# Narrower moving operands in two products of the inner recurrence: 64 and 32 columns in place of 128

**Profile.** How to read it: one execution, slowest core, us unless ns; L and a number is a source line. 1 busy time by engine, 2 the same in 40 slices (tenths; PEclk the granted TensorE clock), 3 DMA queues, 4 the chain that set the end, 5 groups by cost and what they waited for, 6 DMA issues and landing times. The chain is left out here.

```text
span 2557.3 us, 33878 instructions
## 1 busy us (share of the span) xinstructions
PE 2422.7 (95%) x13480; PEld 1543.9 (60%) x13480; DVE 1923.2 (75%) x2512; ACT 1038.7 (41%) x1469; POOL 86.7 (3%) x72
## 2 busy tenths in 40 slices
PE   5999999999998999999999999999979999979797
PEld 4666666666665444444444444444457898868686
DVE  3788888888887988888888888888873677672566
ACT  3333333333333555555555555555522333323321
POOL 0100100100000300000000000000010000000000
PEclk9999999999998999999999999999989999989898
DMA  3223323223223222222222222222120000031200
GB/s 127 92 106 110 117 89 118 107 102 109 107 107 138 73 89 74 87 77 86 81 84 83 84 79 87 80 83 84 60 81 1 1 1 1 1 149 41 91 1 17
DMA packets 104413, 198.56 MB, mean 78 GB/s; under 512 B 9792, under 2 KB 22080, under 8 KB 103232
## 3 DMA queue, kind: packets, MB, share of 16 engines
q1 hardware_dynamic: 104256, 196.40, 21.6%
HBM read 119.56 MB, written 76.81 MB: 77 GB/s over the span
## 5 line engine op out<-in xcount | busy, mean ns | idle before, releaser
L514 DVE TENSOR_TENSOR sums<-sums,probs 128x1024 f32<-128x1024 f32 x496 | 609.9, 1230 | 167.1 <-ACT probs L553 159.1
L305 DVE TENSOR_REDUCE maxima<-sc 128x2 f32<-128x1024 f32 x512 | 603.2, 1222 | 160.8 <-PE sc L372 160.8
L553 ACT ACTIVATE probs<-sc 128x1024 f32<-128x1024 f32 x512 | 512.6, 1022 | 460.1 <-PE sc L581 460.0
L593 PE MATMUL po<-probs,v 128*64 128x512 f32 x2048 | 497.7, 607 | 0.0
L578 PE MATMUL sc<-q,k_hi 64*128 64x512 f32 x2048 | 434.0, 420 | 18.0 <-DVE k_lo L488 18.0
L578 PEld LDWEIGHTS sc<-q,k_hi 64*128 64x128 f32 x2048 | 193.6, 186 | 259.0 <-issue 100.6
L346 PE MATMUL work<-ctxT,wk 128*128 128x512 f32 x1152 | 301.0, 406 | 8.2 <-POOL ctxT L295 8.2
L357 PE MATMUL work<-wv,ctxT 128*128 128x512 f32 x1152 | 300.1, 405 | 0.0
L593 PEld LDWEIGHTS po<-probs,v 128*64 128x64 f32 x2048 | 124.8, 136 | 243.9 <-issue 169.6
L346 PEld LDWEIGHTS work<-ctxT,wk 128*128 128x128 f32 x1152 | 207.5, 189 | 94.2 <-issue 46.2
L357 PEld LDWEIGHTS work<-wv,ctxT 128*128 128x128 f32 x1152 | 207.3, 189 | 85.8 <-issue 46.5
(11 more groups left out here) (249 smaller groups left out, 2344.4 us busy)
## 6 DMA issues: line engine op xcount, KB each, us to landing
keys<-k_out SPq DMA_DIRECT2D x128, 256.0 KB, 2.0
values<-v_out SPq DMA_DIRECT2D x32, 1024.0 KB, 4.3
k_raw<-keys SPq DMA_DIRECT2D x128, 256.0 KB, 2.6
v<-values SPq DMA_DIRECT2D x128, 256.0 KB, 2.4
ctx_raw<-in_ctx SPq DMA_DIRECT2D x16, 768.0 KB, 4.7
w_raw<-in_L_attn_w SPq DMA_DIRECT2D x8, 1024.0 KB, 6.1
w_chunk<-in_L_ffn_w_gate SPq DMA_DIRECT2D x16, 176.0 KB, 2.7
quantised_gate<-w_chunk SPq DMA_DIRECT2D x16, 176.0 KB, 1.8
```

The lines of the kernel that those rows point to most:

```text
L305: dve.tensor_reduce(t.maxima[:, j, qt, :, g], sc[:, m % 2], AX.X, ALU.max).then_inc(sc_free, 1)
L514: dve.tensor_tensor(s, s, probs[:, i % PS], ALU.add).then_inc(sum_dve, 1)
L553: act.activation(probs[:, i % PS], sc[:, i % 2], ACT.Exp, scale=SCALE).then_inc(p_done, 1)
L593: mm = pe.matmul(po[heads_of(h), g % 2, :], v[:, pair % VS, kt, heads_of(h)], probs[:, i % PS, h, :], start=(n == 0), stop=(n == PER - 1))
```

**Timings so far.**

- time, median of 3 runs: 2557.83 us (2557.66 to 2558.14)
- the profiled execution: 2559.08 us, its span 2557.3 us
- mean granted clock of TensorE: 0.978
- PE (matmul) busy: 2422.7 us, 95%
- PEld (weight load) busy: 1543.9 us, 60%
- DVE busy: 1923.2 us, 75%
- ACT busy: 1038.7 us, 41%

**Reference program.**

```python
def step(W, qkv_t):
    q_t, k_t, v_t = qkv_t
    out_t = jnp.einsum('bhij,bhj->bhi', W, q_t)
    err = jnp.einsum('bhij,bhj->bhi', W, k_t) - v_t
    W = W - eff_lr * jnp.einsum('bhi,bhj->bhij', err, k_t)
    return (W, out_t)
W0 = jnp.zeros((B, H, D, D), x.dtype)
_, outs = jax.lax.scan(step, W0, (qT, kT, vT))
out = jnp.moveaxis(outs, 0, 1).reshape(B, T, C)
return out @ wo.T
```

**Change tried.** The value product moves only the head's own 64 columns of `t.vk`, not these and the next head's 64. The product inside the chunk moves only the head's own 32 columns of `u`, not the 128 of its group of four heads. The stationary operands (`y`, `gm`: 128x128) and the number of matmuls stay as they are. The padding head of `t.vk` and the memset that zeroed it go, and VectorE reads the head's own columns at offset 0 of each 128 instead of at offset h * 32.

```diff
-        eta_done, pad_done = sem("eta_done"), sem("pad_done")
+        eta_done = sem("eta_done")
...
-            dve.memset(t.vk[:, :, TH, :], 0.0).then_inc(pad_done, 1)
...
-                        mm = pe.matmul(lo[:, f, h * P:(h + 1) * P], y[:, f, h * P:(h + 1) * P],
-                                       t.vk[:, tok, n:n + 2, :].rearrange("p h d -> p (h d)"), start=True, stop=True)
+                        mm = pe.matmul(lo[:, f, h * P:h * P + 2 * TD], y[:, f, h * P:(h + 1) * P], t.vk[:, tok, n, :],
+                                       start=True, stop=True)
...
-                        mm = pe.matmul(lo[:, f, h * P:(h + 1) * P], gm[:, f, h * P:(h + 1) * P],
-                                       u[:, f * P:(f + 1) * P], start=True, stop=True)
+                        mm = pe.matmul(lo[:, f, h * P:h * P + TD], gm[:, f, h * P:(h + 1) * P],
+                                       u[:, f * P + h * TD:f * P + (h + 1) * TD], start=True, stop=True)
...
-                    own = bass.AP(lo[:, f, 0:TD].tensor, lo[:, f, 0:TD].offset, [list(lo[:, f, 0:TD].ap[0]), [P + TD, HF], [1, TD]])
-                    dve.tensor_tensor(t.o_ttt[:, tok, f * P:(f + 1) * P].rearrange("p (h d) -> p h d", h=HF), own,
+                    dve.tensor_tensor(t.o_ttt[:, tok, f * P:(f + 1) * P].rearrange("p (h d) -> p h d", h=HF), four(lo[:, f, :])[:, :, 0:TD],
                                       o1[:, f * P:(f + 1) * P].rearrange("p (h d) -> p h d", h=HF), ALU.add)\
                        .then_inc(S_["in_out"], 1)
...
-            t.vk = sb("vk", [P, TT, TH + 1, 2 * TD])
+            t.vk = sb("vk", [P, TT, TH, 2 * TD])
```

**Predicted.** The prediction took TensorE's two products to be on the path, paced by weight loads. Gains of 0.5 us at their ends and 1.3 us from closer loads made about -1.8 us: 2556.0 us, range 2548 to 2558.5.

**Outcome.** The kernel needs nearly the same time, 0.17% more.

| | before | after |
|---|---|---|
| time, median | 2557.05 us (2555.96 to 2561.26, 22 runs) | 2560.73 us (2557.74 to 2569.19, 22 runs) |
| ratio | | 1.0017, 95% interval 1.0011 to 1.0024 |
| profiled execution, its span | 2559.08, 2557.3 us | 2564.13, 2562.4 us |
| mean granted clock | 0.978 | 0.977 |

The kernel became slower by 0.17%, some 4 us. For the experiments the kernel before was timed 27 times more, median 2557.88 us; one of these executions took 4673.63 us and isn't in the ratios.

What follows compares the result with a forecast made beforehand.

Steps and rivals of the forecast that it cites:

- both products are on the path: Value product and product inside the chunk: no TensorE idle time before either; together 7.4 us of a round, 29.6 of four.
- the weight loads keep the pace: Both products: loading 128 stationary columns keeps a record near 0.11 us however few columns move, hiding most of the cut.
- the rival with the other pace: Both products: moving columns pace records, loads hide in full; up to 18.6 us saved, about 2543 us; no separate chance given.
- The gain at the ends: Last matmul of each product: fewer columns shorten it by roughly 50 and 80 ns, 0.13 us a round, 0.5 in all.
- The further 1.3 us: Records of both products: if loads alone run closer by 5 ns, 256 records give 1.3 us more.
- The removed memset and the new offset: Padding memset and the sum's new read offset: they lie where nothing is gained, so no term in the sum.
- The clock: TensorE behind the thinner stretches: a lower granted clock, the only way seen to over 0.2% slower; chance 0.04, no term.

**Why the prediction was wrong.**

**The main cause.** The change made the kernel 0.17% slower (2560.73 us against 2557.05, ratio 1.0017, 95% interval 1.0011 to 1.0024) because TensorE's granted clock falls from 2.4 to 1.2 GHz behind the narrowed products. In the profiled execution it fell three times in the recurrence, behind the value product of the first round and behind the product inside the chunk of the first and the second. The stage grew from 290.5 to 297.7 us, measured from its first product to the start of the last record of the product inside the chunk. The whole profiled execution grew by less, 5.05 us, since after began the recurrence 2.0 us earlier than the one of before, a difference of the stages ahead of it. Before and after, the clock is low at the start of the recurrence; the kernel before has no fall in it after that. With the new layout of the result but products as wide as before there was none either, and the time was that of before (ratio 0.9999). With the two products cut further, to 16 and 8 columns, which leaves most of their results out, there was a fall behind each of the eight products, the stage took 306.7 us and the kernel 2574.15 us, 0.70% more than before.

**That both products are on the path: right.** The prediction held that TensorE has no idle time ahead of them and that the next round waits for the second. TensorE has no idle time ahead of either, and the next round begins 0.47 us behind the second, before and after.

**That the weight loads keep the pace: right.** The prediction held that a record stays near 0.11 us, since 128 stationary columns are loaded for it whatever moves. At the full clock the value product took 3.74 us with 128 columns and 3.68 with 64, the other 3.74 with 128 and 3.66 with 32. Halving the load as well brought the latter to 2.05 us; halving the load alone left it at 3.71. So the rival with the other pace, in which the moving columns set it and up to 18.6 us are saved, is out: the value product fell by 0.06 us and not by 1.85. (The prediction put that rival at 2543 us, outside its own range, which began at 2548.) The Trainium skill gives a weight load of P columns P / 1.2 ns ("TensorE: Matmul & The Clock Gate", the section "LDWEIGHTS (loading the stationary operand)"), which for 128 is 107 ns. As a pace the trace comes near it: 3.66 us for 32 records is 114 ns each, 7% more. As the length of one load it doesn't: one record of 128 columns is 192 ns long in the trace, and successive ones overlap. For 64 columns the rule gives an estimate of 53 ns, and 2.05 us for 32 records is 64, part of which is the end of the last record.

**The gain at the ends: right.** The prediction took 0.13 us a round, 0.5 us in all, for the shorter last matmul of each product. From the third value product to the fourth, where after has no fall, it takes 72.17 us against 72.30, 0.13 less. The further 1.3 us that the prediction gave to loads coming slightly closer were not there.

**The removed memset and the new offset: right.** The prediction put both at nothing. For the new layout and offset the kernel with the old widths shows it (ratio 0.9999). The memset was tested in no kernel by itself; the start of the recurrence doesn't depend on it in the eight traces.

**The clock: the step that failed.** The prediction named a lower granted clock behind the thinner stretches as the only way to a kernel slower by more than 0.2%, gave that a chance of 0.04 and the clock no term in the sum, which came to 1.8 us less than before; the range ended at 2558.5 us. The kernel took 2560.73. Its own argument should have raised that chance: if the loads keep the time at 3.7 us while the columns fall to a half and a quarter, the array has a half and a quarter of the work in the same stretch. The missing term is large beside the gain: in the profiled execution the falls cost 7.5 us in two rounds, 2.5 a fall, against 0.5 us won. That the change stayed within 0.2%, to which the prediction gave 0.74, is in part luck: the reason given was a small gain and no loss, and what came was a loss of just under 0.2%. The Trainium skill says in the same page, section "What's actually happening", that the clock is gated by how busy TensorE has been recently. The traces agree on the two levels, and add that a high busy share of PE in the profile doesn't keep the clock up. These are two stretches around the first product inside the chunk of after, then the same of before:

```profile
2032.00:2036.00 4.00, 4.00 (x38) 1.00 0.00 0
2036.00:2043.00 7.00, 6.53 (x13) 0.51 0.00 0
...
2032.00:2036.00 4.00, 4.00 (x36) 1.00 0.00 0
2036.00:2043.00 7.00, 6.53 (x23) 1.00 0.00 0
```

PE is equally busy in both kernels, and the clock falls only where fewer columns move.

**What stays open.** How the loss divides between the two products. In the traced execution of after, 1.6 of the 7.5 us came behind a value product and some 6.0 behind the product inside the chunk; the times of the kernels with one product narrowed point the other way. The product inside the chunk narrowed alone gave a ratio of 1.0002 (0.9993 to 1.0011), with two short falls in its trace; the value product alone gave 1.0012 (1.0003 to 1.0021), but its one trace, of its fastest execution, shows no fall. Which products have a fall behind them differs within one execution, and why stays open: of after's four products inside the chunk two had one. The spread of the times, 2557.74 to 2569.19 us against 2555.96 to 2561.26 before, fits falls that differ between executions too. The mean granted clocks point the same way only in part: the four slowest executions of after (2565.34 to 2569.19 us) have 0.973 to 0.976, where the kernel before has 0.977 to 0.980 in 26 executions at its usual time; but five of after at 2563.3 to 2564.4 us have 0.977, no less than its fastest. Only one execution of each kernel was traced, so the falls in the others are inferred and not shown.

**What to carry to other kernels.**

Before narrowing a moving operand, look at the weight loads: where their busy time equalled that of the matmuls, as here, the time didn't fall until the stationary operand was narrowed with it. Then see how many columns are left in the same stretch: here a product that was as long but thinner brought the clock down for the products behind it, and columns that moved for nothing had kept it up. Look at the granted clock of the stretch behind the change, microseconds wide, not at its mean over the span, which here differed by 0.001.

**What the runs showed of the hardware.**

- Of a load of 128 columns and 128 moving columns in these 32-bit products, neither is hidden slack: 3.74 us for 32 records, 3.66 with the moving columns cut to 32, 3.71 with the load cut to 64, and 2.05 with both cut.
- The clock can fall while PE is 100% busy in the profile: with 32 moving columns PE was busy without a break from 2032 to 2036 us, and the clock was 0.51 from 2036 to 2043 us, though the products of the next round move 512 columns. With 128 moving columns in the same place and PE as busy, it stayed at 1.00. The fall shows from the end of the thin product on and is paid mostly by the products behind it: L955 took 2.05 us instead of 1.10.
